# Expert tiles: factor and bias of the norm move from Pool to VectorE

### What does this kernel compute?

```python
def body(acc, params):
    W1, W2, W3, gm, bt, eid = params
    h = jax.nn.silu(xf @ W1.T) * (xf @ W3.T)
    y = h @ W2.T
    mu = jnp.mean(y, axis=-1, keepdims=True)
    var = jnp.var(y, axis=-1, keepdims=True)
    yn = (y - mu) / jnp.sqrt(var + LN_EPS) * gm + bt
    coeff = jnp.sum(jnp.where(top_e == eid, top_w, 0.0), axis=-1)
    return (acc + coeff[:, None] * yn, None)
...
h = _layernorm(x, axis=-1) * (1 + ca) + sa
x = x + ga * _L0_attn_ref(h, ...)
h = _layernorm(x, axis=-1) * (1 + cb) + sb
x = x + gb * _L0_ffn_ref(h, ...)
```

### What was edited?

VectorE subtracts the mean and multiplies by the factor in one instruction, then multiplies by the inverse root and adds the bias in another, for each tile of a pair. It reads the buffer number of each tile's expert from the table itself. Pool keeps the product with the routing weight, now written as a product of two tensors, and the indirect store.

```diff
-                    def apply(u):
-
+                    def apply(n, u):
+
+                        bufs = [dve.value_load(tab[0:1, T_BUF, bass.ds(n - 1 + i, 1)], min_val=0, max_val=RING - 1)
+                                for i in range(2)]
                         for i in range(2):
-                            dve.tensor_scalar(yb[:, (u - 1 + i) % 4, :], rows_of(u, i), ymv[:, i, 0:1], yr[:, i:i + 1],
-                                              ALU.subtract, ALU.mult)
+                            dve.scalar_tensor_tensor(yb[:, (u - 1 + i) % 4, :], rows_of(u, i), ymv[:, i, 0:1],
+                                                     gm[:, bufs[i], :], ALU.subtract, ALU.mult)
                         dve.drain()
                         dve.sem_inc(y_applied, 2)
-                        dve.sem_inc(y_normed, 2)
+                        for i in range(2):
+                            y = yb[:, (u - 1 + i) % 4, :]
+                            dve.scalar_tensor_tensor(y, y, yr[:, i:i + 1], bt[:, bufs[i], :], ALU.mult, ALU.add)
+                            dve.drain()
+                            dve.sem_inc(y_normed, 1)
...
-                        apply(u)
+                        apply(n, u)
...
-                            buf = pool.value_load(tab[0:1, T_BUF, bass.ds(i + u, 1)], min_val=0, max_val=RING - 1)
                             y = yb[:, u % 4, :]
                             pool.wait_ge(y_normed, i + u + 1)
-                            pool.tensor_tensor(y, y, gm[:, buf, :], ALU.mult)
-                            pool.drain()
-                            pool.tensor_tensor(y, y, bt[:, buf, :], ALU.add)
-                            pool.drain()
-                            pool.tensor_scalar(y, y, xt[:, u, WEIGHT:WEIGHT + 1], None, ALU.mult)
+                            pool.tensor_tensor(y, y, xt[:, u, WEIGHT:WEIGHT + 1].to_broadcast((P, D)), ALU.mult)
                             pool.tensor_copy(dest[:, u % 2:u % 2 + 1], xt[:, u, DEST:DEST + 1].bitcast(U32))
```

### What does the profiler show before the change?

The page is one execution under the profiler, slowest core; times in us unless marked ns, Lnnn a source line. Parts: engine busy times, 40 slices in busy tenths (PEclk is TensorE's granted clock), DMA queues, the critical chain, the costliest instruction groups (busy, mean ns, idle before and its releaser), DMA issues. The chain is left out here.

```text
span 1689.7 us, 25211 instructions
## 1 busy us (share of the span) xinstructions
PE 1331.1 (79%) x6232; PEld 603.5 (36%) x6233; DVE 885.1 (52%) x2533; ACT 796.0 (47%) x1191; POOL 476.7 (28%) x655
## 2 busy tenths in 40 slices
PE   5447698799986999998989990169999998999920
PEld 2222233234321333333332240136555655556610
DVE  4565555644677456564555426514545554445526
ACT  1225667687666577775778862012222222222300
POOL 4002002000052030112212211314555555556650
PEclk9667799899998799998899995579999999999975
DMA  2133212230211244032331302234232234441327
GB/s 91 75 60 49 31 41 38 33 53 30 69 41 24 38 91 75 1 63 39 72 81 37 40 27 86 89 108 146 88 125 88 88 88 125 132 125 45 101 80 300
DMA packets 72034, 127.29 MB, mean 75 GB/s; under 512 B 10672, under 2 KB 42032, under 8 KB 68880
## 3 DMA queue, kind: packets, MB, share of 16 engines
q1 hardware_dynamic: 62112, 100.34, 24.9%
q0 software_dynamic: 6960, 19.54, 3.4%
q10 hardware_dynamic: 2880, 6.42, 1.0%
HBM read 184.45 MB, written 33.43 MB: 129 GB/s over the span
## 5 line engine op out<-in xcount | busy, mean ns | idle before, releaser
L655 ACT ACTIVATE probs<-ps 128x1024 f32<-128x1024 f32 x512 | 506.7, 1026 | 171.3 <-PE ps L778 167.0
L778 PE MATMUL ps<-qS,kS 97*128 97x512 bf16 x1024 | 317.9, 404 | 19.3 <-ACT probs L655 15.1
L793 PE MATMUL ps<-probs,vh 128*32 128x512 f32 x2048 | 292.0, 644 | 0.1
L1279 PE MATMUL ps<-w,xT 128*128 x640 | 290.7, 597 | 0.4 <-issue 0.4
L970 DVE TENSOR_REDUCE gmax<-ps 128x2 f32<-128x512 f32 x256 | 168.4, 687 | 187.2 <-PE ps L726 184.6
L778 PEld LDWEIGHTS ps<-qS,kS 97*128 97x128 bf16 x1024 | 83.1, 101 | 262.9 <-ACT probs L655 192.6
L1298 PE MATMUL ps<-w2b,hT 128*128 x640 | 156.8, 389 | 6.1 <-issue 4.5
L1279 PEld LDWEIGHTS ps<-w,xT 128*128 128x128 f32 x640 | 116.5, 192 | 117.2 <-issue 117.2
L1318 ACT ACTIVATE gate<-ps 128x512 f32<-128x512 f32 x80 | 47.8, 597 | 226.6 <-PE ps L1279 226.6
L1342 DVE TENSOR_TENSOR hh<-gate,ps 128x512 f32<-128x512 f32 x80 | 55.0, 687 | 168.8 <-ACT gate L1318 155.0
L726 PE MATMUL ps<-kgD,pq 97*128 97x512 bf16 x256 | 98.1, 414 | 53.8 <-DMA kgD<-kgp 27.6
(11 more groups left out here) (238 smaller groups left out, 1535.9 us busy)
## 6 DMA issues: line engine op xcount, KB each, us to landing
w<-w_t SPq DMA_DIRECT2D x160, 512.0 KB
w2b<-w_t SPq DMA_DIRECT2D x80, 512.0 KB
qS<-pq SPq DMA_DIRECT2D x96, 128.0 KB
kS<-pq SPq DMA_DIRECT2D x96, 128.0 KB, 6.8
xt<-xs SPq DMA_DIRECT2D x80, 136.0 KB, 2.2
gm<-ln_g SPq DMA_DIRECT2D x80, 128.0 KB
bt<-ln_b SPq DMA_DIRECT2D x80, 128.0 KB
Xn<-x SPq DMA_DIRECT2D x4, 1024.0 KB, 4.9
```

The costliest lines, as they stand in the source:

```text
L655: act.activation(probs[:, n % PSLOTS, :], ps[:, 2 * (n % 2):2 * (n % 2) + 2, :].rearrange("p a n -> p (a n)"), ACT.Exp, scale=SCALE).then_ ...
L778: last = pe.matmul(ps[:, 2 * (n % 2) + half, :], kS[0:ROWS, g % 2, h, k * P:(k + 1) * P], qS[0:ROWS, g % 2, h, half * 512:(half + 1) * 512 ...
L793: last = pe.matmul(ps[32 * h:32 * h + 32, 4 + half, :], vh[:, b % 2, k, at:at + 32], probs[:, (kk * HQ + h) % PSLOTS, half * 512:(half + 1 ...
L1279: last = pe.matmul(ps[:, 2 + 2 * (u % 2) + k, :], xT[:, u % 2, c * P:(c + 1) * P], w13[:, buf, (k * DC + c) * F:(k * DC + c + 1) * F], sta ...
```

### How long did it take before?

| what | before |
|---|---|
| time, median of three runs | 1688.87 us (1683.63 to 1695.46) |
| the profiled execution, its own time | 1691.46 us |
| its span | 1689.7 us |
| TensorE matmul busy | 1331.1 us (79%) |
| VectorE busy | 885.1 us (52%) |
| ScalarE busy | 796.0 us (47%) |
| Pool busy | 476.7 us (28%) |
| L1401, product with the factor, Pool, x80 | 60.1 us, 751 ns each |
| L1403, addition of the bias, Pool, x80 | 58.4 us, 730 ns each |
| L1405, product with the weight, Pool, x80 | 75.5 us, 944 ns each |
| L1412, indirect store, Pool, x80 | 84.2 us, 1052 ns each |

### What was predicted before the run?

The prediction took Pool to set the expert tiles' pace, near 6.25 us each. TensorE's recovered waits (15 us) plus an earlier end (14 us) made 29 us off 1,690: 1660 us, 8 in 10 between 1642 and 1682.

### Faster or slower?

Faster: a run takes 2.7% less time than it did.

| what | before | after |
|---|---|---|
| time, median | 1690.95 us (4 runs) | 1642.75 us (4 runs) |
| ratio | | 0.9726 [0.97, 0.9753] |
| span of the profiled execution | 1689.7 us | 1641.0 us |
| TensorE matmul busy | 1331.1 us | 1317.2 us |
| VectorE busy | 885.1 us | 900.1 us |

What follows compares the result with a forecast made beforehand.

Steps and rivals of the forecast that it cites:

- The main cause: Expert tiles: Pool, at 6.25 us a tile, sets the pace and frees row buffers late, costing TensorE 17.1 us.
- The term that failed: TensorE in the expert tiles: lost time on late rows scales to 21 us, of which 15 us is gained.
- The discount for the weight loads: TensorE's waits for rows: only 15 of 21 us counted, as weight loads share the queue with the rows.
- Pool's idle time: Pool ahead of the bias addition, 1200 to 1600 us: 95.9 us of idle time that waits for nobody.
- The tail: End of the expert tiles: 5 + 12 us sooner, less about 3 us for VectorE's longer chain: 14 us.
- VectorE's longer chain: End of the expert tiles: VectorE's added work takes about 3 us off the gain there.
- the 17 that the prediction counted: End of the expert tiles: 5 + 12 us sooner, before about 3 us off for VectorE's chain.
- the 3.1 that the prediction had for a tile: Pool after the change: about 3.1 us for a tile, with 2.56 us taken from a 5.66 us period.
- VectorE's addition: VectorE in each pair: two instructions of some 0.4 us, table reads, address work and drains, 2 to 4 us.
- the wait would just cover the addition: VectorE's 2.95 us wait for the gate in each pair covers most of its added work, though barely.
- its way to a slower kernel: VectorE's addition reaches 4 us in a pair and bounds: about 1715 us; slower by over 1% given 0.10.

### Why was the prediction right in the main, and where its terms were off?

The change made the kernel 48.2 us faster (1690.95 to 1642.75 us); the prediction said 29 us (1660 us, 1642 to 1682), so the direction held and the time lies just inside the range's lower edge; one of the four runs, 1641.61 us, fell below it. About 4 us of the gain between the two profiled executions lie before the expert tiles, in code that wasn't changed.

**The main cause**, Pool as the pace of the expert tiles, was predicted and is shown. With Pool shortened alone (factor and bias left out, and VectorE as it was) the kernel took 1641.65 us; with VectorE changed and Pool's passes put back it took 1700.54 us, against 1687.09 us for the kernel before in the same comparison. Pool releases the buffers for the rows, and TensorE went at 5.77 us for a tile as soon as Pool no longer needed 6.25. Shortening Pool took away two passes, two drains and the old form of the weighting together; what each of these is worth was not separated.

**The term that failed is TensorE's.** The prediction scaled TensorE's waits for rows to 21 us and counted on 15 of them, as weight loads share the queue with the rows. The part from TensorE's first transpose of rows to its last product fell by 32.0 us (507.9 to 475.9). There were two reasons. The discount for the weight loads was wrong: after the change no wait for rows is left from 1200 to 1600 us. The loads still hold rows up (the slowest row load landed 6.4 us after issue, 6.5 before), but SyncE, which issues them, waited for Pool's release 21 times in place of 70, so they are asked for earlier. And waiting also costs busy time: over the stage (1109 to 1618 us before, 1104.5 to 1581.5 us after) idle time fell from 28.6 to 7.1 us, that is by 21.5 us, and busy time from 480.4 to 469.9 us, by another 10.5 us for the same matmuls.

That 21.5 is so near the 21 of the prediction is chance: the waits for rows fell by 17.3 us only (57.3 to 40.0; all eleven that went had lain between 1200 and 1600 us, so there was nothing to scale up), and the rest were mostly gaps behind them, ahead of the products with `w2b`.

Of the 10.5 us some are the clock's. In the kernel before, after TensorE had stood still for 1.97 us up to 1239.56 us, the granted clock was 0.50, its 1.2 GHz level, from 1240.0 to 1242.5 us, and eight products with `w2b` took 3.37 us in place of 1.89 (the longest single one 791 ns, against 478 ns after the change). The clock fell like this behind three of the eleven waits, which by such groups (3.37, 3.43 and 3.04 us) comes to some 4 us by estimate; after the change it was 1.00 from 1117.5 us to the last product. The rest of the 10.5 us was not traced to a cause.

The Trainium skill, in "Perfetto Trace Analysis", section "Tensor Engine Instruction (MATMUL, LD_WEIGHTS)", says that the profile's end of a matmul is an estimate and not observed; so the split between idle and busy is to be read with care, and the 32.0 us between two starts is the firmer number.

**Pool's idle time was misread.** The prediction took the 95.9 us ahead of the bias addition as time that waits for nobody. It ends 0.2 to 0.3 us after Pool's own store of the tile before has landed, in every tile: 2.5 us after issue as a rule, 4.8 to 6.3 us while an expert's weights come in. With 15 of the 16 weight loads left out, all tiles using the first expert's weights, Pool kept its three passes and TensorE still ran without a gap from 1200 to 1550 us: 1651.46 us, with TensorE's part at the same 475.9 us. So leaving out the loads brought 36 us where shortening Pool brings 45 to 48: it is the late landings beside weight loads that put a Pool of 5.66 us for a plain tile above TensorE's 5.77. Either remedy was enough for TensorE's part; the change's shorter passes also cut the tail. The change did not make the stores land sooner; it left less to do behind a landing. A store that landed 5.1 us after issue was followed by the next one 8.24 us after it before the change (1409.72 and 1417.96 us); with a landing after 5.2 us that was 6.22 us after the change (1410.37 and 1416.59 us), so about 3.1 us of work behind a landing became 1.0.

**The tail** was sized nearly right: 14 us predicted, 11.9 measured (28.4 to 16.5 us from the last product to the last store). VectorE's longer chain cost 4.7 us there, in place of the 3 assumed: with Pool shortened alone the tail was 11.8 us. Without that chain the gain at the end would be 16.6 us, near the 17 that the prediction counted before it took the 3 off. And Pool's last two stores came 3.45 us apart instead of the 3.1 that the prediction had for a tile, because the second waited 1.66 us for the first to land: its subtraction of the two passes from the period left out that wait.

**VectorE's addition** to its work on a pair, estimated at 2 to 4 us, was 1.69 us in one pair of each kernel: from the first statistics to the next gated product it took 8.50 us after (1412.72 to 1421.22) and 6.81 us before (1413.42 to 1420.23). That pair of before holds two instructions that took 1.70 us together where another pair's took 0.91, so 1.7 to 2.5 us is as near as these traces give it. VectorE's wait for the gate (ScalarE's silu) fell from 2.95 to 0.42 us in a pair. So the prediction's reading that the wait would just cover the addition held, and its way to a slower kernel, with VectorE as the bound, did not come about.

**Contention between Pool and VectorE** was not in the prediction. The changed kernel with two more Pool passes behind each store took VectorE's busy time in 100 us from 57 to 68 us, and one execution of that kernel lost 2.8 us in TensorE's part and 5.0 us in the tail; its median was 1655.86 us, 13 us above the changed kernel, and what made the slower runs is open. The Trainium skill, in "SBUF — State Buffer", section "Who interferes with whom", states that a VectorE instruction with two SBUF inputs contends with a Pool instruction that reads SBUF. The trace agrees: VectorE's instruction with the factor, whose two tensors lie in SBUF, took up to 1885 ns with those passes and at most 487 ns without them. An instruction with one tensor as input was stretched too: in the kernel before, VectorE's normalisation took up to 1367 ns, and at most 415 ns with Pool shortened alone.

### What carries over to other kernels?

An engine at 28% busy over the span, or 53% in its stage (270.7 of 509.0 us), can set the pace: look at the spacing of its instructions from tile to tile, not at its busy time, and compare the mean with the best case, since a few long tiles may be what lifts it over the next engine. Idle time that is put down to nobody deserves a look at what lands just as it ends; here it was the engine's own store. And when two engines run within a tenth of each other, the gain is not the passes that were removed but the way down to the second engine's pace, plus what the end gets shorter (32.0 and 11.9 us here).

### What did the runs show of the hardware?

- In the kernel before, Pool's pass behind a store and a drain began 0.20 to 0.29 us after the store had landed, in all 79 tiles, whether it landed 2.5 or 6.3 us after issue. The drain between the passes is the likely place of that wait; it was not taken away by itself, so this is read from times alone.
- A store by Pool landed later while SyncE's loads ran: 2.5 us after issue at the median, 4.8 to 6.3 us beside an expert's weights and 6.7 us beside the loads for the last stage, in the kernel before.
- The product of 128x256 with a weight of each partition took Pool 944 ns written with a scalar operand and 617 ns written as a product of two tensors, one of them broadcast.
- After the change VectorE stood idle for about 1.6 us ahead of the first instruction that uses the two buffer numbers (53.4 us in 33 times from 1200 to 1600 us; 1.1 us in 7 times ahead of the instruction in its place before). The table reads and the addresses lie there; they were not taken away by themselves.
